# A two-layer GAT and a two-layer GCN on one core: where the second GAT layer's attention products are taken, when the first products of a batch are turned, and how the third layer's edge sums are stored

### Which function is being tuned?

```
h  = relu(layernorm(x))
h  = relu(gat(h, W1, att_src1, att_dst1, b1));  x = x + gat(h, W2, att_src2, att_dst2, b2)
h  = relu(layernorm(x))
h  = relu(gcn(h, W1', b1'));                    x = x + gcn(h, W2', b2')

gat: h = x @ W;  e = leaky_relu((h @ att_src)[src] + (h @ att_dst)[dst], 0.2)
     e = exp(e - max over dst);  alpha = e / (sum over dst);  out = segment_sum(alpha * h[src]) + b
gcn: h = x @ W;  norm = rsqrt(deg)[src] * rsqrt(deg)[dst];  out = segment_sum(h[src] * norm) + b
```

### What does the change do?

The parts, in the order of the diff:

1. The turns of a batch behind ordinary tiles are at g - 7, g - 4, g - 1; behind another batch they stay at g - 3, g - 2, g - 1. This concerns the batches at g = 178, 248 and 286.
2. The rows of layer 2 from position 39 on are stored 771 wide: column 768 holds a one, 769 and 770 the row's products with att_src2 and att_dst2. `att_of_rows` takes them on DVE, once for each of 40 row tiles (`e_prod` takes the unused elementwise result), at the end of the window after the tile's; `store` waits for them. The edge rows of layer 2 and the mixed rows of layer 3 are gathered 771 wide. `e_out_wide` is stored 771 wide too.
3. In layer 2 the edge tiles take no dot products: the score is a sum of two columns. The 20 edge tiles start at window 161.
4. The att vectors of layer 2 are loaded into the buffers of bias 3 and 4, at window 99; bias 3 and 4 follow at windows 159 and 160, and `chain_scales`, which reads bias 3, goes from window 154 to 160.
5. The third layer's edge sums write two buffers in turn, `e_tmp` and `e_out`, each with a semaphore of its own; they start one window later (233) and SP stores one ahead of that window's `store`.
6. On ACT `weights` stands ahead of `make_z`, in both GAT layers.

```diff
@@ order_of_tiles / put_batch
-        follows = b > 0 and seq[g - 1].chain
-        last = [t.g for t in seq if t.chain and t.layer == 4][-THREE:]
-        turns = [last[0], last[1], g - 1] if last and b > 0 and last[1] >= g - 12 else [g - 3, g - 2, g - 1]
+        apart = 1 if seq[g - 1].chain else 3
+        turns = [g - 1 - 2 * apart, g - 1 - apart, g - 1]
@@ build
-    EDGES = {1: begin["2"] + 2, 2: begin["3"] + 2}
-    plain_at = {begin["4"] + 4 + (7 * j) // 5: j for j in range(ET)}
+    EDGES = {1: begin["2"] + 2, 2: begin["3"] + 3}
+    plain_at = {begin["4"] + 5 + (7 * j) // 5: j for j in range(ET)}
...
+    wide = nc.dram_tensor("rows_2", [ROWS - FROM[2] * P, D + 3], F32).ap()
+    table[2] = wide[:, 0:D]
...
+        atts2_bc, attd2_bc = bias_bc[3], bias_bc[4]
@@ sync
             def store(t):
                 sp.wait_ge(row_ready, t.hr + 1)
-                sp.dma_start(table_tile(t.layer, t.pos), row_out[t.slot][:, :]).then_inc(row_stored[t.slot], 16)
+                if t.layer == 2 and t.pos >= PURE:
+                    sp.wait_ge(att_ready, t.an + 1)
+                    rows = wide[(t.pos - PURE) * P:(t.pos - PURE + 1) * P, :]
+                    sp.dma_start(rows, row_wide[t.slot][:, :]).then_inc(row_stored[t.slot], 16)
+                else:
+                    sp.dma_start(table_tile(t.layer, t.pos), row_out[t.slot][:, :]).then_inc(row_stored[t.slot], 16)
...
+            def plain_store(j):
+                sp.wait_ge(edge_done, 2 * ET + j + 3)
+                sp.dma_start(table_tile(3, NT + j), last_out[j % 2]).then_inc(plain_stored[j % 2], 16)
...
             def load_bias(n):
+                if n == 3:
+                    sp.wait_ge(att_ready, FREE - PURE + MIXED)
@@ scalar, window
+                if gat and not first and now is not None:
+                    weights(now + h0)
                 for t in due(w + 1):
                     make_z(t)
...
-                if gat and not first and now is not None:
-                    weights(now + h0)
@@ vector
+            def att_of_rows(t):
+                if t.an == 0:
+                    dve.wait_ge(atts2_loaded, 32)
+                dve.wait_ge(row_ready, t.hr + 1)
+                row = row_wide[t.slot]
+                V.tensor_tensor_reduce(e_prod[:, :], row[:, 0:D], atts2_bc[:, :], 1.0, 0.0, ALU.mult, ALU.add,
+                                       row[:, D + 1:D + 2]).then_inc(att_src_done, 1)
+                dve.wait_ge(att_src_done, t.an + 1)
+                V.tensor_tensor_reduce(e_prod[:, :], row[:, 0:D], attd2_bc[:, :], 1.0, 0.0, ALU.mult, ALU.add,
+                                       row[:, D + 2:D + 3]).then_inc(att_ready, 1)
+                dve.wait_ge(att_ready, t.an + 1)
...
@@ edge_scores
+                    of_dst = eh[slot][:, D + 2:D + 3]
+                    V.tensor_tensor(score[:, 0:1], eg[slot][:, D + 1:D + 2], of_dst, ALU.add)
+                    V.tensor_tensor(score[:, 1:2], eh[slot][:, D + 1:D + 2], of_dst, ALU.add).then_inc(score_done, 1)
@@ edge_sums, third layer
-                    dve.wait_ge(e_stored, (h + 1) * 16)
-                    base = last_base[j % 4]
-                    V.tensor_tensor(e_out[:, 0:SPLIT], base[:, 0:SPLIT], e_lo, ALU.add)
+                    if j < 2:
+                        dve.wait_ge(e_stored, (2 * ET + 1) * 16)
+                    else:
+                        dve.wait_ge(plain_stored[j % 2], (j // 2) * 16)
+                    base, to = last_base[j % 4], last_out[j % 2]
+                    V.tensor_tensor(to[:, 0:SPLIT], base[:, 0:SPLIT], e_lo, ALU.add)
@@ vector, window
-                    if first and now is not None:
+                    if first and now is not None and layer == 1:
                         edge_dots(layer, now, (0, 1))
...
                 for t in due(w + 2):
                     (prepare_first if t.layer == 1 else prepare_third if t.layer == 3 else prepare_even)(t)
+                if late:
+                    att_of_rows(late)
```

More of the change, by code:

```diff
@@ L170, in number_tiles @@
         t.slot = t.g % 2
+        if t.layer == 2 and t.pos >= first_source:
+            t.an = number(t, "an")
         if t.layer == 4 or not t.chain:
@@ L370, in build @@
         dinv_grow = sb("dinv_grow", [P, 2, NT])
-        eg = [edge_mem[:, s * (D + 1):(s + 1) * (D + 1)] for s in range(2)]
-        eh = [edge_mem[:, 2 + (2 + s) * D:2 + (3 + s) * D] for s in range(2)]
+        eg = [edge_mem[:, s * (D + 3):(s + 1) * (D + 3)] for s in range(2)]
+        eh = [edge_mem[:, (2 + s) * (D + 3):(3 + s) * (D + 3)] for s in range(2)]
         pos_src = sb("pos_src", [P, ET], I32)
@@ L501, in build @@
         e_stored = sem("e_stored")
+        plain_stored = [sem(f"plain_stored{s}") for s in range(2)]
         base_stored = [sem(f"base_stored{s}") for s in range(3)]
@@ L621, in window @@
                         load_x(t)
+                if w - 1 in plain_at:
+                    plain_store(plain_at[w - 1])
                 t = tile(w, -1)
@@ L743, in load @@
                     if t.mixed and t.pos == FREE:
-                        pool.wait_ge(e_stored, 16 * ((t.layer - 1) * ET + 1))
+                        if t.layer == 4:
+                            for s in range(2):
+                                pool.wait_ge(plain_stored[s], (ET + 1 - s) // 2 * 16)
+                        else:
+                            pool.wait_ge(e_stored, 16 * ((t.layer - 1) * ET + 1))
                     rows_free(pool, t)
@@ L754, in load @@
                     idx = perm if not t.mixed else perm_agg if t.layer == 2 else pos_agg
-                    gather(row_in[t.in_slot][:, :], idx[:, t.pos:t.pos + 1], table[t.layer - 1][0:rows - FROM[t.layer - 1] * P, :], pool_loaded[t.in_slot])
+                    to, frm = (row_in_wide, wide) if t.layer == 3 else (row_in, table[t.layer - 1])
+                    gather(to[t.in_slot][:, :], idx[:, t.pos:t.pos + 1], frm[0:rows - FROM[t.layer - 1] * P, :], pool_loaded[t.in_slot])
                 if t.layer == 3:
@@ L773, in edge_rows @@
                 pool.wait_ge(edge_done, h + 1)
-                gather(eg[slot][:, 0:D], of_src[:, j:j + 1], table[layer][0:NP - FROM[layer] * P, :], e_rows[slot])
-                gather(eh[slot][:, :], of_dst[:, j:j + 1], table[layer][0:NP - FROM[layer] * P, :], e_rows[slot])
+                rows, n = (table[1][0:NP, :], D) if layer == 1 else (wide[0:NP - PURE * P, :], D + 3)
+                gather(eg[slot][:, 0:n], of_src[:, j:j + 1], rows, e_rows[slot])
+                gather(eh[slot][:, 0:n], of_dst[:, j:j + 1], rows, e_rows[slot])
             def find_positions(j):
@@ L1623, in window @@
                     result(t)
+                if t and t.layer == 2 and t.pos >= PURE:
+                    late = t
+                else:
+                    late = None
                 if t and t.layer == 3 and t.chain:
@@ L1642, in window @@
                     if first and now is not None:
-                        edge_dots(layer, now, (2,))
+                        if layer == 1:
+                            edge_dots(layer, now, (2,))
                         edge_scores(layer, now)
@@ L1658, in window @@
                     low_parts(t)
+            for s in range(2):
+                V.memset(row_wide[s][:, D:D + 1], 1.0)
+            V.memset(e_out_wide[:, D:D + 3], 0.0)
             V.memset(e_src[:, :], PAD)
```

75 lines of the change are left out of this document (43 added, 32 removed).

### Where does the old version spend its time?

How to read it: one execution, slowest core, us unless ns; L and a number is a source line. 1 busy time by engine, 2 the same in 40 slices (tenths; PEclk the granted TensorE clock), 3 DMA queues, 4 the chain that set the end, 5 groups by cost and what they waited for, 6 DMA issues and landing times.

```text
span 2160.5 us, 34890 instructions
## 1 busy us (share of the span) xinstructions
PE 2103.2 (97%) x12917; PEld 1312.5 (61%) x12917; DVE 1418.8 (66%) x3186; ACT 951.1 (44%) x1328; POOL 851.6 (39%) x1067
## 2 busy tenths in 40 slices
PE   7999999999999999999998999999998999999997
PEld 4666666556666666666665556666665666656664
DVE  8989754435776675435897888565466547876652
ACT  4444454434554554444554454333333343334442
POOL 3221167614332321344544443443344422336552
PEclk9999999999999999999999999999999999999999
DMA  5998899994555559998786443576797626776552
GB/s 185 237 223 200 229 216 195 214 233 161 192 176 196 197 180 245 230 219 217 261 282 214 166 161 132 165 248 223 265 318 281 226 103 213 245 223 215 196 193 93
DMA packets 297486, 451.94 MB, mean 209 GB/s; under 512 B 193267, under 2 KB 193465, under 8 KB 297190
## 3 DMA queue, kind: packets, MB, share of 16 engines
q1 hardware_dynamic: 256950, 277.12, 46.0%
q0 software_dynamic: 40368, 172.60, 25.5%
HBM read 234.94 MB, written 179.89 MB: 192 GB/s over the span
## 4 chain that ended last, share of the span: by engine, by line
PE 86%; DVE 6%; DMA 3%; ACT 2%; issue 2%; POOL 1%; SPq 0%; POOLq 0%; ACTq 0%; DVEq 0%
PE ps_h L1077 67%; PE ps_h L1096 9%; PE ps_z L1040 4%; PE ps_e L1175 1%; PE ps_e L1176 1%; PE ps_e L1165 1%; PE ps_e L1166 1%; DMA rows<-e_out 1%; DVE edge_mem L1393 1%; DVE bn L1264 1%; DVE x_keep L1290 0%; DVE x_keep L1286 0%; DMA edge_mem<-meta_rows 0%; DMA out<-res,perm_out 0%; DVE res L1382 0%
## 5 line engine op out<-in xcount | busy, mean ns | idle before, releaser
L1077 PE MATMUL ps_h<-w_hi,x_keep 128*128 128x384 f16 x2568 | 526.4, 326 | 1.1 <-issue 1.1
L1077 PE MATMUL ps_h<-w_hi,z_hi 128*128 128x384 f16 x1572 | 388.0, 329 | 1.5 <-DVE w_lo L1254 1.5
L1077 PE MATMUL ps_h<-w_lo,z_hi 128*128 128x384 f16 x1572 | 387.4, 328 | 0.0
L1077 PE MATMUL ps_h<-w_hi,z_lo 128*128 128x384 f16 x1572 | 386.4, 328 | 0.0
L1077 PEld LDWEIGHTS ps_h<-w_hi,x_keep 128*128 128x128 f16 x2568 | 249.9, 98 | 164.7 <-issue 2.4
L1077 PE MATMUL ps_h<-w_lo,x_keep 128*128 128x384 f16 x1284 | 313.7, 326 | 0.0
L903 ACT ACTIVATE row_out<-ps_h,grow 128x768 f32<-128x768 f32 x159 | 142.9, 899 | 366.8 <-PE ps_h L1077 365.9
L1330 DVE TENSOR_TENSOR z_lo<-ps_z,z_hi 128x768 f16<-128x768 f32 x131 | 125.0, 954 | 155.5 <-ACT z_hi L916 155.4
L734 POOL TENSOR_SCALAR veps<-mv 128x1 f32<-128x1 f32 x158 | 43.8, 277 | 458.0 <-DVE mv L1267 455.5
L1361 DVE TENSOR_TENSOR res<-z,res 128x768 f16<-128x768 f32 x107 | 102.3, 956 | 183.7 <-ACT res L949 94.3
L1077 PEld LDWEIGHTS ps_h<-w_lo,z_hi 128*128 128x128 f16 x1572 | 154.9, 99 | 104.1 <-issue 3.6
(11 more groups left out here) (252 smaller groups left out, 3609.9 us busy)
## 6 DMA issues: line engine op xcount, KB each, us to landing
rows<-row_out SPq DMA_DIRECT2D x199, 384.0 KB, 3.8
rows<-e_out SPq DMA_DIRECT2D x60, 384.0 KB, 4.6
row_in<-in_x SPq DMA_DIRECT2D x40, 384.0 KB, 4.3
row_in<-rows SPq DMA_DIRECT2D x40, 384.0 KB, 5.1
x_rows<-pre SPq DMA_DIRECT2D x40, 384.0 KB, 3.7
res<-x_rows SPq DMA_DIRECT2D x40, 384.0 KB, 4.4
pure_rows<-row_out SPq DMA_DIRECT2D x39, 384.0 KB, 2.6
row_in<-pure_rows SPq DMA_DIRECT2D x39, 384.0 KB, 4.9
```

The costliest lines, as they stand in the source:

```text
L1077: last = nc.tensor.matmul(ps_h[s][:, a, 0:HALF], zp[:, c, :], wp[:, c, a * HALF:(a + 1) * HALF], start=(c == 0 and zp is zh and wp is hi), ...
```

### What were the times without the change?

| | |
|---|---|
| median of 3 runs | 2168.01 us (2162.92 to 2172.12) |
| the profiled execution | 2162.72 us, of which span 2160.5 us |
| mean granted clock of TensorE | 0.991 |
| PE busy | 2103.2 us (97%) |
| DVE busy | 1418.8 us (66%) |
| ACT busy | 951.1 us (44%) |
| POOL busy | 851.6 us (39%) |
| DMA | mean 209 GB/s |

### What happened to the run time?

The kernel now needs 1.0% less time.

| | before | after |
|---|---|---|
| median, first chip | 2166.32 us (2162.92 to 2172.12, 5 runs) | 2142.77 us (2139.98 to 2151.71, 5 runs) |
| ratio, with its 95% interval | | 0.990 (0.9883 to 0.9916) |
| median, another chip | 2171.2 us (11 runs) | 2151.09 us (6 runs), ratio 0.9894 (0.9876 to 0.9913) |
| the profiled execution | 2162.72 us, span 2160.5 | 2151.71 us, span 2149.8 |

The kernel is 20 to 24 us faster, 1.0%. The forecast was 2141, 26.8 us less. The median lies within 2 us of it, but the gain is smaller than forecast: the ratio would have been 0.9876, just outside the interval. Part of the closeness is the starting point: the forecast started from 2168.01 us, and with two more runs the median of before is 1.7 us lower.

A forecast was written before the change was run, and what follows sets the result against it. PE, busy 97% of the span, bounds the kernel, so only its stalls count. 1.2 + 6.3 + 5.3 + 12.5 + 3.5 - 2.0 = 26.8 us off 2162.7 gives 2135.9, as a median 2141.2; range 2124 to 2159.

The forecast's parts named there:

- D: Third layer's edge sums (1514 to 1684 us): 14.0 us lost, 1.5 left with two sum buffers, a gain of 12.5.
- A: Start of layer 2's edge tiles (1012 to 1130 us): loss falls from 4.0 to 2.8 us, a gain of 1.2.
- E: Turns ahead of the last batches (1890 to 1932 us): loss falls from 5.3 to 1.8 us, a gain of 3.5.
- windows 160 to 163: Sign of being wrong, at the start of layer 2's edge tiles: these windows lose more than 4 us.
- B: First batch's turns (1130 to 1180 us): loss falls from 10.9 to 4.6 us, a gain of 6.3.
- C: Four batches beside edge tiles (1180 to 1343 us): loss falls from 6.5 to 1.2 us, a gain of 5.3.
- 64 of 68 us: First batch's turns: DVE's work, with batch tiles spread over three windows each, fits into the time, but barely.
- Low part again about 0.9 late twice: Ahead of the last batches: the batch's low part on DVE still comes 0.9 us late, two times; 1.8 us left.
- F: Row products and transposes in crossed windows: the later stores cost 2.0 us, with ends 0 and 4.
- Rival 5: Crossed windows 125 to 157: transposes land beyond the 8.3 us that remain, PE stalls in each, 2187 us; chance 0.06.
- 3 us more: First batch: lost if the two stalls near 2 us also bring slow pairs; the sum would be 24.
- rival 2: Third layer's edge sums: the buffer wait becomes another DMA's, the 12.5 us gain is lost, 2154 us; chance 0.12.

The follow-up runs named there:

- experiment 1: Kernel before with only the third layer's edge sums writing two buffers in turn; ratio to before 0.9963 (0.995 to 0.9976).
- experiment 3: Kernel before with only the turns of a batch behind ordinary tiles at g - 7, g - 4, g - 1; ratio to before 1.0086, 18 us slower.
- experiment 5: Kernel after with the turns of every batch back at g - 3, g - 2, g - 1; ratio to before 0.9935 (0.9912 to 0.9958).
- experiment 6: Kernel after with the edge weights behind z again on ACT; ratio to before 0.9901 (0.988 to 0.9922), the same as after.
- experiment 10: Kernel after with the low part of a batch's tile ahead of the preparation on DVE; ratio to before 0.988 (0.986 to 0.9901).
- after's second profile: Kernel after, unchanged, run again beside three others on one chip; ratio to before 0.9894 (0.9876 to 0.9913).
- experiment 11: Kernel after with the x rows gathered ahead of the first edge rows on POOL at window 159; ratio to before 0.9892 (0.9873 to 0.991).
- experiment 7: Kernel after with one of each row tile's two products done twice; one run, windows 131 to 156 took 147.6 us, 1.1 more than after.

### Why was the prediction right, and where not?

The two largest causes were right, D and the products out of the edge tiles together with the turns at the first batch. Two terms had their mechanism wrong, A and E. One sign that the prediction had named for being wrong did appear: windows 160 to 163 lost 5.5 us (two stalls of 1.5 and 2.3, and 1.7 of slow pairs), and it had set the bound at 4.

**Two sum buffers (D): right.** Forecast a gain of 12.5; 11.1 in experiment 1, 10.5 to 11.7 in the whole. What stayed was not DVE's own work but one wait of 1.89 us for a carried row: on ACT `sum_carry` stands behind the z of the batch's tile, which the turns apart had put into window 240 (ACT in after):

```profile
1608.82 1.03 ACT L966 ACTIVATE z<-x_keep,nmr,rstd 128x768 f32<-128x768 f32 x1 [2.12 <-POOL nmr L761]
1609.75 0.46 ACT L1044 ACTIVATE edge_mem<-ps_e 1x385 f32<-1x385 f32 x1
```

With `sum_carry` first that wait went, one of 1.06 us for a low part came at window 244, and the stretch fell to 134.5 (135.4 with the low part first alone).

**Products out of the edge tiles (B, C): right.** The trace said that DVE sets the pace there, and taking 3 us out of every 14.6 is what the turns apart rest on: without it they lose 4.8 us at the first batch (experiment 3), with it they win 5.7 (experiment 5). The prediction gave the move no price of its own. C left 0.7 us by the price and 1.6 by the lengths (experiment 6), for 1.2 said, and z was what came late, as said.

**Turns apart: right at the first batch.** Forecast 6.3 together with the rest of B, measured 10.9 - 5.6 = 5.3, and 5.7 for the turns by themselves in experiment 5. The two waits at the batch's low part came where the prediction put them, 1.92 and 2.04 us for its 1.9 and 0.7; the second was low by 1.3. "64 of 68 us" for DVE was too full: its profile shows 46.9 us busy in the 68 us of the table above, the rest in gaps and waits, so what made the low part late was its place on the queue. DVE in the first of these windows, and PE:

```profile
1133.36 0.95 DVE L1318 TENSOR_TENSOR pre<-row_in_wide,row_x 128x768 f32<-128x768 f32 x1
...
1136.53 0.95 DVE L1358 TENSOR_TENSOR z_lo<-ps_z,rank_mem 128x768 f16<-128x768 f32 x1
```
```profile
1137.62 0.85 PE L1072 MATMUL ps_z<-ident,z 128*128 128x128 f32 x6 [1.92 <-DVE z_lo L1358]
```

The preparation, which nobody needs so soon, stands ahead of the low part that PE waits for.

**Weights ahead of z: wrong.** The step "with them first and DVE free earlier the seven e_self stalls go" named two causes and weighed neither. All of it was the second: the order alone cost about 0.2%, and undone in the changed kernel it leaves no wait for the weights in windows 180 to 204 and gives 1.6 us back there.

**Turns apart, last batches (E): wrong.** The step that failed: "Low part again about 0.9 late twice". It counted DVE's work as if it ran on; but in window 282 DVE stood for gathered rows ahead of the preparation, and the low part behind both. (Slow pairs are two matmuls in 0.84 us in place of 0.49, the granted clock at its half level.)

```profile
1901.34 1.02 DVE L1339 SCALAR_TENSOR_TENSOR pre<-row_in_wide,dinv,bias_bc 128x768 f32<-128x768 f32 x1 [1.89 <-DMA row_in_wide<-rows,pos_agg]
...
1903.76 0.95 DVE L1358 TENSOR_TENSOR z_lo<-ps_z,rank_mem 128x768 f16<-128x768 f32 x1
```
```profile
1904.86 0.84 PE L1072 MATMUL ps_z<-ident,z 128*128 128x128 f32 x6 [2.16 <-DVE z_lo L1358]
```

The stall is 2.3 us, and 1.6 of slow pairs follow. 3.5 us were forecast, 0.2 came. That this was the step is shown by experiment 10, where the low part no longer stands behind them and these waits are 0.5 us each. The size varies with the execution: the same code lost 3.7 us in one wait in after's second profile, and 1.9 and 1.1 us without slow pairs in experiment 11.

**The start of the edge tiles (A): wrong by sign.** Forecast +1.2, measured 4.0 - 5.8 = -1.8. The first of the two remaining stalls, from `chain_scales`, came as priced (1.5 for 1.3). The second was 2.3 us and not 1.4, slow pairs of 1.7 us followed it, and its cause was another: "the first gather waits for a store that is 4 to 5 us later" had been read for the edge rows alone. On POOL the gather of x rows stands behind that wait, which the prediction had the means to see. Experiment 11 shows it: with the x rows ahead of that wait, the second stall is gone. Rows of after, DVE in front of the late low part, and PE:

```profile
1044.46 0.29 DVE L1388 CUSTOM_DVE_ANT_0 edge_mem<-bias_bc,ident 128x128 f32<-128x128 f32 x1 [1.04 <-DMA bias_bc<-in_L_gnn_b]
...
1048.47 0.22 DVE L1397 TENSOR_SCALAR b_turned<-b_turned,chain_sc 128x6 f32<-128x6 f32 x1
1048.60 0.95 DVE L1362 TENSOR_TENSOR z_lo<-ps_z,z_hi 128x768 f16<-128x768 f32 x1
...
1052.05 0.96 DVE L1318 TENSOR_TENSOR pre<-row_in_wide,row_x 128x768 f32<-128x768 f32 x1 [2.50 <-issue]
```
```profile
1049.70 0.84 PE L1072 MATMUL ps_z<-ident,z 128*128 128x128 f32 x6 [1.36 <-DVE z_lo L1362]
...
1058.49 0.88 PE L1072 MATMUL ps_z<-ident,z 128*128 128x128 f32 x6 [2.10 <-ACT z L966]
...
1059.71 0.84 PE L1109 MATMUL ps_h<-w_lo,z_hi 128*128 128x384 f16 x2
```

**Products and transposes (F): hidden.** 2.0 were forecast. Nothing was lost in after's first profile, 0.7 us at window 124 in its second, where the prediction had put its 1.5. In a crossed window of after the row is ready at 911.9, the products end at 913.9, `cross_rest` goes at 914.34, and PE needs it at 910.99 + 11.7 = 922.7:

```profile
913.80 0.08 DVE L1380 DVE_READ_ACCUMULATOR2_ANT row_wide<- 128x1 f32 x1
914.34 1.26 SPq L594 DMA_TRANSPOSE x_keep<-res  x1
```

The transposes between 874 and 1020 us landed like this, against 3.2/4.0/6.2 in the earlier trace rows:

```profile
DMA to landing us min/median/max: 2.6/4.3/7.0
```

Rival 5 stayed away by 1.3 us: 7.0 at the longest where 8.3 were to be had.

**The sum.** Terms and measures: 1.2, 6.3, 5.3, 12.5, 3.5, -2.0 against -1.8, 5.3, 5.8, 11.7, 0.2, 0. The two misses of 3 us each and small ones come to 5.6 us, so that by the terms the forecast should have been 2147. The measured median lies under that by no more than the runs' own scatter: the medians differ by 23.5 us on the first chip and by 20.1 on the other. The time was met closer than the sum deserved, and that part is luck.

On the clock: of PE's waits of 1.9 to 2.2 us in after, two were followed by slow pairs (2.10 and 2.16) and three were not (1.89, 1.92, 2.04); in experiment 7 one of 1.92 was, with 0.84 us for two matmuls, about as in the earlier trace rows; in experiment 5 one of 3.16 wasn't. The Trainium skill ("TensorE: Matmul & The Clock Gate", Part 1) has activity release the throttled state, and the traces agree that idle time brings it back, but the length of a single wait did not tell which ones do. It cost 3.6 us here, in A and E. The "3 us more" that the prediction set beside its sum has this size, but it was meant for the two waits at the first batch, which had next to none.

On rival 2 and its rule (the Trainium skill, "DMA: Bandwidth & Descriptors", "Queues, rings and completion order", completions landing behind earlier writes): a second buffer shortens no landing by it. The trace agrees: the stores of the sums land in 2.3/5.2/9.7 us (min/median/max) before and in 2.3/5.3/8.1 after, and none needed to be shorter. With two buffers a store may take two turns, and no wait was left.

### What carries over to other kernels?

Where an engine's time bounds a stage, first take work out of it: reordering around it only renamed the wait, and a spreading that was worth 5.7 us at the first batch afterwards cost 4.8 us there in the kernel before, and 12.8 more at a buffer that was still single. A wait moved later on an in-order queue delays all that stands behind it, loads for other stages among them, so read the queue past the instruction that waits. Behind each gain look at which instruction the other engine waits for and what stands ahead of it that nobody needs yet: low parts ahead of preparations, x rows ahead of edge rows and a carried row ahead of z, together with the weights behind z again and the scales later in their window, gave 8.7 us more by the medians, with no new buffer.

### What did the runs show beyond that?

One stretch of 21 windows, the same instructions in every kernel, took 127.9 to 138.4 us in 14 profiles, with the median landing of its transposes between 7.3 and 10.5 us, beside the small transfers of the node order. Length and landing go together only loosely (8.9 us in the longest, 10.3 in one of 134), so the landings are not shown to be the whole cause. So a single profile can differ by 0.5% from another of the same kernel, and stages have to be compared one by one.
